# Two pairs of lookahead in a mixing loop, its additions in the heads' phase, and a routing table built in quarters

**Profiler page.** One profiled execution on the slowest core, in us unless ns is written; L12 is line 12 of the kernel. 1 busy time (PEld: TensorE's weight loads), 2 busy tenths in 40 slices (PEclk: granted clock), 3 DMA queues, 4 the chain that ended last, 5 costly groups with the idle time before them and its releaser, 6 DMA issues. The chain is left out here.

```text
span 1875.3 us, 37697 instructions
## 1 busy us (share of the span) xinstructions
PE 1617.8 (86%) x11654; PEld 1414.2 (75%) x11654; DVE 1322.8 (71%) x3538; ACT 875.7 (47%) x2316; POOL 478.3 (26%) x620
## 2 busy tenths in 40 slices
PE   6989379999956999999999999899974389996998
PEld 4768279999956777777787786777853378886998
DVE  6847746666637887887877878878754657774787
ACT  3435345444425484574764855846722433321111
POOL 2423233433322021010120210110001255552343
PEclk9979579999987999999999999999985589998999
DMA  3337332324121112011021120120104033322222
GB/s 120 114 97 257 115 124 88 104 84 133 48 56 38 29 33 56 18 41 43 27 47 28 36 53 23 36 51 21 30 27 152 24 99 110 113 91 57 61 79 58
DMA packets 122973, 132.45 MB, mean 71 GB/s; under 512 B 56484, under 2 KB 103680, under 8 KB 121660
## 3 DMA queue, kind: packets, MB, share of 16 engines
q1 hardware_dynamic: 92578, 71.26, 13.4%
q0 software_dynamic: 23168, 51.22, 9.5%
q10 hardware_dynamic: 7108, 8.70, 1.4%
HBM read 81.75 MB, written 40.18 MB: 65 GB/s over the span
## 5 line engine op out<-in xcount | busy, mean ns | idle before, releaser
L1963 DVE SCALAR_TENSOR_TENSOR mx_xs<-mx_padded,mx_taps,mx_xs 128x228 f32<-128x228 f32 x594 | 232.6, 450 | 17.7 <-ACT mx_xs L1811 9.8
L1450 PE MATMUL x_ps_up<-x_rowsT_hi,x_up_hi 128*128 128x256 f32 (+1 forms) x668 | 194.8, 292 | 11.5 <-issue 5.8
L1450 PE MATMUL x_ps_up<-x_rowsT_lo,x_up_hi 128*128 128x256 f32 (+1 forms) x668 | 190.2, 285 | 0.0
L1450 PE MATMUL x_ps_up<-x_rowsT_hi,x_up_lo 128*128 128x256 f32 (+1 forms) x668 | 189.5, 284 | 0.0
L2153 PE MATMUL mx_ps_out<-w_out,mx_zs 128*114 128x256 f32 x704 | 174.5, 391 | 3.8 <-DVE mx_zs L2037 3.8
L2144 PE MATMUL mx_ps_fm<-mx_att_block,mx_vals 114*64 114x114 f32 x1408 | 165.4, 390 | 7.4 <-ACT mx_att_block L1792 4.1
L1736 POOL TENSOR_TENSOR mx_mark<-mx_mark 1x1 f32<-1x1 f32 x11 | 4.9, 445 | 642.2 <-DVE mx_index L1860 563.1
L1838 ACT ACTIVATE mx_y<-mx_zs 128x456 f32<-128x456 f32 x88 | 50.2, 581 | 239.3 <-DVE mx_zs L2037 239.3
L2153 PEld LDWEIGHTS mx_ps_out<-w_out,mx_zs 128*114 128x114 f32 x704 | 118.1, 177 | 56.2 <-issue 28.0
L1461 PE MATMUL x_ps_down<-x_down_hi,x_inner_hi 128*128 128x256 f32 (+1 forms) x518 | 153.0, 295 | 4.5 <-DVE x_inner_lo L1404 2.5
L1363 ACT ACTIVATE x_act_out<-x_ps_up,x_up_bias 128x256 f32<-128x256 f32 x184 | 87.9, 478 | 144.3 <-PE x_ps_up L1450 144.3
(11 more groups left out here) (350 smaller groups left out, 4827.3 us busy)
## 6 DMA issues: line engine op xcount, KB each, us to landing
expert_rows<-x_result SPq DMA_DIRECT2D x48, 256.0 KB, 2.4
expert_rows<-at_zeros SPq DMA_DIRECT2D x9, 1024.0 KB, 7.8
mx_att_block<-mx_att SPq DMA_DIRECT2D x198, 45.1 KB
tk_patches<-in_patches SPq DMA_DIRECT2D x22, 342.0 KB
x_up_raw<-in_w_in POOLq DMA_DIRECT2D x7, 1024.0 KB
x_down_raw<-in_w_out POOLq DMA_DIRECT2D x7, 1024.0 KB
lam_rows<-mx_level_parts SPq DMA_DIRECT2D x22, 228.0 KB
at_raw<-in_in_proj SPq DMA_DIRECT2D x9, 512.0 KB, 5.8
```

The costliest lines, as they stand in the source:

```text
L1450: ins = pe.matmul(out, wt[p][:, u, k, m * 128:m * 128 + w], xt[:, k, :], start=(k == 0 and c == 0), stop=(k == KE - 1 and c == 2))
L1963: v.scalar_tensor_tensor(dst, padded[:, n % RING, :, c:c + SEQ], taps[:, n, c:c + 1], dst, ALU.mult, ALU.add).then_inc(conv_step if c < TA ...
```

**Starting point.**

- time, median of 3 runs: 1874.64 us (1873.72 to 1878.31)
- profiled execution, its own time: 1877.1 us
- span of the profile: 1875.3 us
- granted TensorE clock, mean of the span: 0.914
- busy: PE, DVE, ACT, POOL: 1617.8, 1322.8, 875.7, 478.3 us
- mixing, first to last turn: about 582 to 1404 us of the span, some 75 us a pair
- PE busy in a window of 75 us in mixing: 69.7 to 70.6 us, granted clock 0.95 to 0.98
- holders written (`L1139`), first and second routing: at 244.6 us and at 1503.0 us
- taps, L1963: 594 instructions, 450 ns each
- additions L1866 and L1869, a tile: 0.48 us each

**Reference program.**

```python
h = h + ffn0(_layernorm(h))            # top 2 of 8 experts: routing, then experts
h = h + _L1_attn_ref(_layernorm(h))    # mixing
h = h + ffn1(_layernorm(h))            # routing again
# _L1_attn_ref, one sequence:
zxbcdtdl = hidden_states @ in_proj_w.T + in_proj_b
xBC = silu(sum(xp[:, i:i + T, :] * conv_w[:, i] for i in range(4)))   # the taps
dt = softplus(dt + dt_bias)
lam = softplus(L * dl)
att = qk * decay * lam_ts
y = einsum('bhts,bshp->bthp', att, x * dt[..., None]) + x * D
yz = y * silu(z)
y = yz * rsqrt(mean(yz * yz) + EPS) * norm_w
return y @ out_proj_w.T + out_proj_b
```

**Modification.** In mixing the stream rows, `ahead`, get two buffers, and rows are loaded, gathered and added two pairs ahead. The additions and moments leave the taps and go to the end of the heads' phase: tile 0 behind group 6, tile 1 around the last sum of squares. The root of the next pair now starts with the first taps. `dtl` and `grown` get tiles of their own, as `gathered` is now filled during their lifetime. The gather is issued behind the transposes of the pair before. VectorE's and SyncE's loops hold two pairs a turn, four turns, and the last three pairs stand behind the loop; before the loop, two pairs are prepared. In routing the halves' table is made in quarters, in turn with the rows' tables, ScalarE multiplies three quarters and VectorE the last, and ScalarE's wait for the store of the hidden rows moves behind its multiplications.

Cut: the declarations and TensorE's waits for the new semaphore of the last quarter, `stream_in` as a list, and renamings in the heads' phase.

```diff
@@ -991,15 +995,15 @@
             if scores_in is not None:
                 for part in range(SPLITS):
                     split_part(part)
+            act.wait_ge(tokens_ready, 1)
+            for quarter in range(3):
+                c, z = divmod(quarter, 2)
+                act.wait_ge(hot_step, quarter + 1)
+                for t in range(z * SPAN, (z + 1) * SPAN):
+                    ins = act.activation(half_token[:, c, t, :], half_token[:, c, t, :].bitcast(F32), ACT.Copy, scale=token[:, t:t + 1])
+                ins.then_inc(hot_ready, 1)
             if not load_hidden:
                 act.wait_ge(hidden_out, 16)
-            act.wait_ge(tokens_ready, 1)
-            for c in range(2):
-                act.wait_ge(hot_step, c + 1)
-                for t in range(NT):
-                    ins = act.activation(half_token[:, c, t, :], half_token[:, c, t, :].bitcast(F32), ACT.Copy, scale=token[:, t:t + 1])
-                    if t in (SPAN - 1, NT - 1):
-                        ins.then_inc(hot_ready, 1)
 
         @block.vector
         def _(v):
...
@@ -1126,15 +1130,27 @@
             def tile_rows(x, n):
                 return x.unsqueeze(2).broadcast_to([R, x.shape[1], n])
 
-            for c in range(2):
-                v.tensor_tensor(half_token[:, c], count_up[:, 0:HALVES].unsqueeze(1).broadcast_to([R, NT, HALVES]),
-                                tile_rows(half_f[:, c, :], HALVES), ALU.is_equal).then_inc(hot_step, 1)
-            for c in range(2):
-                for z in range(2):
-                    if c == 1:
-                        v.wait_ge(row_used, z + 1)
-                    v.tensor_tensor(row_hot[:, z], count_up[:, :].unsqueeze(1).broadcast_to([R, SPAN, 128]),
-                                    tile_rows(row_f[:, c, z * SPAN:(z + 1) * SPAN], 128), ALU.is_equal).then_inc(row_ready, 1)
+            def half_hot(c, z):
+                part = slice(z * SPAN, (z + 1) * SPAN)
+                return v.tensor_tensor(half_token[:, c, part], count_up[:, 0:HALVES].unsqueeze(1).broadcast_to([R, SPAN, HALVES]),
+                                       tile_rows(half_f[:, c, part], HALVES), ALU.is_equal)
+            def row_of(c, z):
+                v.tensor_tensor(row_hot[:, z], count_up[:, :].unsqueeze(1).broadcast_to([R, SPAN, 128]),
+                                tile_rows(row_f[:, c, z * SPAN:(z + 1) * SPAN], 128), ALU.is_equal).then_inc(row_ready, 1)
+            half_hot(0, 0).then_inc(hot_step, 1)
+            row_of(0, 0)
+            half_hot(0, 1).then_inc(hot_step, 1)
+            half_hot(1, 0).then_inc(hot_step, 1)
+            row_of(0, 1)
+            step(half_hot(1, 1))
+            v.wait_ge(tokens_ready, 1)
+            v.tensor_tensor(half_token[:, 1, SPAN:], half_token[:, 1, SPAN:].bitcast(F32), tile_rows(token[:, SPAN:], HALVES),
+                            ALU.mult).then_inc(last_hot_ready, 1)
+            for z in range(2):
+                v.wait_ge(row_used, z + 1)
+                row_of(1, z)
...
-        ahead = sb("ahead", [R, 2, E])
+        ahead = sb("ahead", [R, 2, 2, E])
...
-        dtl, grown = (gathered[:, b].rearrange("p c e -> p (c e)").rearrange("p (t c) -> p t c", t=2) for b in range(2))
+        dtl = sb("dtl", [R, 2, DTL])
+        grown = sb("grown", [R, 2, DTL])
...
 
-            def turn(i, last):
-                if not last:
+            def turn(i, p, more=True, last=False):
+                if more:
 
                     sp.wait_ge(residual_ready, i + 1)
-                    front_load(i + 1)
...
+            with sp.Fori(0, (PAIRS - 3) // 2) as k:
+                for p in range(2):
+                    turn(2 * k + p, p)
+            turn(PAIRS - 3, 0)
+            turn(PAIRS - 2, 1, more=False)
+            turn(PAIRS - 1, 0, more=False, last=True)
             sp.wait_ge(result_stored, 16 * (PAIRS + 1))
 
...
 
-            def turn(i, last):
-
-                pool.wait_ge(ahead_ready, 2 * i + 2)
-                if not last:
-                    pool.wait_ge(index_ready, i + 2)
+            def marker(n):
+                pool.wait_ge(marked, n)
+                pool.tensor_tensor(mark[:, 1:2], mark[:, 0:1], mark[:, 0:1], ALU.add).then_inc(marked, 1)
+            def turn(i, more):
 
                 pool.wait_ge(lam_stored, 32 * i + 32)
 
                 pool.wait_ge(out_read, i + 1)
-                pool.wait_ge(marked, i + 1)
-                pool.tensor_tensor(mark[:, 1:2], mark[:, 0:1], mark[:, 0:1], ALU.add).then_inc(marked, 1)
-                if not last:
-                    front_gather(i + 1)
+                marker(2 * i + 2)
 
                 for h in range(2):
                     for p in range(2):
...
+                    pool.wait_ge(turned_ready, i + 2)
+                    marker(2 * i + 3)
+                    front_gather(i + 2)
 
             pool.wait_ge(index_ready, 1)
             front_gather(0)
...
             pool.tensor_tensor(first_bias[:, :], fm_bias[:, 0:CONV_TILES], taps[:, :, TAPS - 1], ALU.mult).then_inc(first_bias_ready, 1)
+            pool.wait_ge(index_ready, 2)
+            pool.wait_ge(turned_ready, 1)
+            marker(1)
+            front_gather(1)
             pool.wait_ge(zero_filled, 2)
             for p in range(2):
                 pool.dma_start(total_of[LROWS + p * SPT:LROWS + (p + 1) * SPT], io["block_of"].rearrange("(b t) (c s) -> b t c s", b=SPT, c=SPT)[:, 0]).then_inc(own_cast, 16)
-            with pool.Fori(0, PAIRS - 1) as i:
-                turn(i, False)
-            turn(PAIRS - 1, True)
+            with pool.Fori(0, PAIRS - 2) as i:
+                turn(i, True)
+            turn(PAIRS - 2, False)
+            pool.sem_inc(marked, 1)
+            turn(PAIRS - 1, False)
 
         @block.scalar
...
 
                 v.tensor_copy(index[:, :, :], slots[:, :, bass.ds(2 * i, 2)].rearrange("p c h -> p h c")).then_inc(index_ready, 1)
 
-            def front_shares(i, tiles):
-                v.wait_ge(stream_in, 16 * i + 16)
-                for h in tiles:
-                    v.wait_ge(gather_done[h][0], 16 * i + 16)
-                    step(v.scalar_tensor_tensor(ahead[:, h, :], gathered[:, h, 0, :], shares[:, 0, bass.ds(2 * i + h, 1)],
-                                                ahead[:, h, :], ALU.mult, ALU.add))
-                    v.wait_ge(gather_done[h][1], 16 * i + 16)
-                    v.scalar_tensor_tensor(ahead[:, h, :], gathered[:, h, 1, :], shares[:, 1, bass.ds(2 * i + h, 1)],
-                                           ahead[:, h, :], ALU.mult, ALU.add).then_inc(ahead_ready, 1)
-                    v.wait_ge(ahead_ready, 2 * i + h + 1)
-                    moments(v, step, ahead[:, h, :], stats[:, h], mv[:, h, :]).then_inc(moments_ready, 1)
+            def front_shares(i, k, p, h):
+                v.wait_ge(stream_in[p], 16 * k + 16)
+                v.wait_ge(gather_done[h][0], 16 * i + 16)
+                step(v.scalar_tensor_tensor(ahead[:, p, h, :], gathered[:, h, 0, :], shares[:, 0, bass.ds(2 * i + h, 1)],
+                                            ahead[:, p, h, :], ALU.mult, ALU.add))
+                v.wait_ge(gather_done[h][1], 16 * i + 16)
...
 
-            SHARES_AFTER = 8
-
-            def turn(i, last):
+            NORMED_AFTER = 8
+            def turn(i, k, p, more=True, last=False):
                 v.tensor_copy(dt_now[:, :, :], soft[:, :, 0:HEADS]).then_inc(dt_copied, 1)
                 v.wait_ge(out_read, i + 1)
-                v.tensor_tensor(residual[:, :, :], ahead[:, :, :], out_bias[:, :].unsqueeze(1).broadcast_to([R, 2, E]),
+                v.tensor_tensor(residual[:, :, :], ahead[:, p, :, :], out_bias[:, :].unsqueeze(1).broadcast_to([R, 2, E]),
                                 ALU.add).then_inc(residual_ready, 1)
-                if not last:
-                    front(i + 1)
+                if more:
+                    front(i + 2)
 
                 def taps_of(n, c):
 
@@ -1964,21 +1994,18 @@
                                            ALU.mult, ALU.add).then_inc(conv_step if c < TAPS - 2 else conv_done, 1)
 
                 root = iter(())
+                if not last:
+                    v.wait_ge(moments_ready, 2 * i + 4)
+                    root = front_root(i + 1)
                 for n in range(0, CONV_TILES, 2):
                     for c in range(TAPS - 1):
                         taps_of(n, c)
                         next(root, None)
                         taps_of(n + 1, c)
                         next(root, None)
-                    if n in (SHARES_AFTER - 2, SHARES_AFTER) and not last:
-
-                        front_shares(i + 1, [int(n == SHARES_AFTER)])
-                    if n == SHARES_AFTER and not last:
-                        v.wait_ge(moments_ready, 2 * i + 4)
-                        root = front_root(i + 1)
-                    if n == SHARES_AFTER + 6 and not last:
+                    if n == NORMED_AFTER and not last:
...
```

(106 more changed lines are left out.)

**Estimate beforehand.** Mixing was taken as bound by TensorE's waits for ScalarE, behind VectorE's taps and loop edges. Mixing's 14.5 us and routing's 3 made 17.5, taken as 16: 1858.5 us from 1874.6, range 1850 to 1868.

**Outcome.** New time over old: 0.9835, so faster.

The kernel after took 1843.27 us (median of 4 runs, 1841.56 to 1847.0) beside 1874.18 us for the kernel before; the ratio is 0.9835, with a 95% interval of 0.9812 to 0.9857. That is 30.9 us less, where 16 had been predicted, and outside the predicted range.

A forecast was written before the change was run, and what follows sets the result against it.

The forecast's parts named there:

- mixing's sum: Mixing stage: 12 + 7 gained, less 2 and 2.5 in deductions, about 14.5 us less.
- The wait at the loop's edge: Mixing, TensorE's first wait of a pair: gone with six of nine VectorE loop edges, 1.15 us each, 7 us less.
- The wait from the additions between the taps: Mixing, TensorE's second wait of a pair: gone in all ten pairs that have it, about 12 us less.
- The two deductions: Mixing: additions in the heads' phase cost 0.25 us a pair, 2 us; preparing one more pair beforehand costs TensorE 2.5 us.
- One wait's price: Mixing: TensorE's waits for ScalarE's read of the projection banks, 18.7 us in 16 waits, about 1.17 us each.
- Routing, said to be worth 3 us: Both routings: with quarters, TensorE's quarters start earlier, about 2.5 us less in the first and 0.7 in the second.
- The cut from 17.5 to 16 us: Whole kernel: the summed gain of 17.5 us was lowered to 16 for what is not seen.
- The feared case: Heads' phase: additions delay last sum of squares and product by 3.5 us in nine pairs, about 1891 us; slower given 0.04.

The follow-up runs named there:

- additions in the taps, loop (both versions): Kernel after with additions and moments back between the taps, four gather waits at a pair's start (1867.45 us) or in the heads' phase of the pair before (1868.5 us).

**Why the prediction was wrong.**

The waits were named rightly, and mixing's sum was mis-sized: 14.5 us less was forecast for it, and it gave 25.4 of the 30.0 us between the two spans. The main cause of the 30.9 us: with the additions and moments out of the taps, and six of nine jumps back of VectorE's loop gone, VectorE no longer holds up ScalarE's reads of the projection banks, so TensorE loses its two waits in a pair. The projections went from 27.1 to 24.1 us in a pair, and to 25.3 in the three pairs that still begin at a jump back.

- **The wait at the loop's edge, said to be worth 1.15 us at six edges, 7 us.** An edge is a jump back of VectorE's loop, where VectorE stands about 2.1 us. The cause was right: with only the loop changed to two pairs the kernel took 1866.39 us beside 1873.63, with one of the two waits gone from every second pair. The price was too small: 7.2 us for five edges, and 5.4 us more for the last three when VectorE's loop was written out, so 1.45 to 1.8 us an edge and some 9 us for six.
- **The wait from the additions between the taps, said to be worth 12 us.** This step failed most. Pairs without an edge took 72.9 us with the two-pair loop alone and 71.3 in the kernel after, pairs at an edge 74.4 and 72.9: 1.5 us in nine pairs, 13.6 us, where 1.17 us a pair had been taken, less 0.25 for the heads' phase. The first pair fell from 76.2 to 73.4 us, another 2.9, where one wait of 1.17 us had been taken. Before, its additions had also waited 0.56 and 1.39 us for the gathers in the midst of the taps:

```profile
596.03 0.48 DVE L1866 SCALAR_TENSOR_TENSOR mx_ahead<-mx_gathered,shares,mx_ahead 114x256 f32<-114x256 f32 x1 [0.56 <-DMA mx_gathered<-expert_rows,mx_index]
597.90 0.48 DVE L1869 SCALAR_TENSOR_TENSOR mx_ahead<-mx_gathered,shares,mx_ahead 114x256 f32<-114x256 f32 x1 [1.39 <-DMA mx_gathered<-expert_rows,mx_index]
```

  With the additions in the taps but the rows gathered two pairs ahead the first pair took 73.6 to 73.8 us, so most of the 2.9 us come with the earlier gathers and not with the place of the additions. Together that makes 16.5 us. Put back between the taps in a program without a loop, the additions, with the root and normalizing that follow them, cost 10.5 us (1848.38 against 1837.84 us): there a pair has 1.15 us of it and the wait shows 0.8 us of idle and not 1.17. In two kernels that had the additions in the taps and kept the loop, the wait was 1.17 to 1.32 us in the loop's pairs without an edge and 0.79 us in the pairs behind the loop. So their price depends on whether the pair is run in a loop; why is not shown.
- **The two deductions, 2 us for the heads' phase and 2.5 us ahead of the first pair.** The second never came. The setup grew by only 0.4 us up to TensorE's first projection; VectorE's taps then begin 5.6 us behind it where they began 2.6 us behind it before, and TensorE, which runs the first 5 us of this pair at a granted clock of 0.5 (1.2 GHz) in both kernels, after an idle stretch of some 28 us ahead of the transposes, and is four banks ahead, has no wait in this pair's projections. I had charged a delay of VectorE to TensorE without asking how much of it the four banks take up. Whether the first deduction came stays open, and it is contained in the 13.6 us above. The additions and moments take 3.1 us a pair. From the first matmul of the heads to the next pair the mean went from 34.2 to 34.4 us, 2.0 us in nine pairs, most of it in the three pairs at an edge, and TensorE's waits for the last product went from 3.8 to 5.0 us in eleven pairs; but in the two programs without a loop it was 34.3 us with them in it and without them.
- **One wait's price, read as the idle time of 1.17 us.** That was a part of the error under both waits. TensorE's timeline of the kernel before:

```profile
1110.36 0.27 PE L2113 MATMUL mx_ps_fm<-mx_normedT_hi,w_lo 128*128 128x228 f32 x1
1111.80 0.37 PE L2113 MATMUL mx_ps_decay<-mx_normedT_hi,w_hi 128*128 128x228 f32 x1 [1.17 <-ACT mx_xs L1811]
1112.01 0.27 PE L2113 MATMUL mx_ps_decay<-mx_normedT_lo,w_hi 128*128 128x228 f32 x1
1112.12 0.28 PE L2113 MATMUL mx_ps_decay<-mx_normedT_hi,w_lo 128*128 128x228 f32 x1
```

  Undisturbed, these matmuls start 0.11 us apart, though each is shown as 0.27 us long. Across the wait the starts are 1.44 us apart, and the next start follows 0.21 us later: 1.33 + 0.10 = 1.43 us are lost, not 1.17. Fifteen such waits went in pairs 2 to 10 (nine from the additions, six from the edges), so the 0.26 us each are 3.9 us of the miss. The Trainium skill (Perfetto Trace Analysis, Summary: the profiler window per engine type) says that TensorE's reported end is an estimate, not an observation; the spacing of 0.11 us under durations of 0.27 agrees with that.
- **Routing, said to be worth 3 us.** With the old routing put back the kernel after took 3.2 us more in the median, with overlapping runs; the traces show 3.8 us against that kernel and 4.3 against the kernel before. This term held.
- **The cut from 17.5 to 16 us "for what is not seen"** only widened the miss.

With the terms as measured: 9 for the edges, 16.5 for the additions and their gathers, 3.2 for routing, less 0.2 (setup and last pair), is 28.5 of 30.9 us. The other 2.4 us are not assigned to a part; runs of one kernel scatter by 1.5 to 9 us from lowest to highest. The feared case, additions that hold up the last sum of squares by their full length, did not occur: in each of the first ten pairs of both traces TensorE starts the sums 0.22 us behind the start of its last product matmul, and the longest heads' phase is 0.7 us over the mean of the others.

**What to carry to other kernels.**

Price a wait of TensorE by the starts of its instructions on either side and not by the idle time that is shown, and price work moved to another phase by the slack of its consumer there: here 3.1 us a pair fitted into idle time of VectorE and cost TensorE between nothing and 0.2 us. Where a short loop's edge stands at the head of a chain that bounds the next phase, fewer edges pay by themselves: in this kernel six of nine gave some 9 us with no arithmetic saved. Before a change in a loop is judged by one run, look at the engine's waits for issue behind the edge, since a different order of instructions can bring one of 3 us with it.

**What the runs showed of the hardware.**

An edge of VectorE's loop over pairs, a jump back to its start, costs 2.1 to 2.4 us of waiting for issue in every kernel here that has one. In the two kernels that had the additions in the taps and kept the loop, a second such wait of 3.0 to 3.4 us follows after two instructions, at each of their three edges; no other kernel has it. The third part of the profile's page counts the packets of instructions:

| kernel | packets of q14 | edges with a wait for issue | second wait |
|---|---|---|---|
| before | 83 | 9 | none |
| after | 62 | 3 | none |
| after, with the old routing | 62 | 3 | none |
| two-pair loop alone | 68 | 4 | none |
| no loop | 50 | 0 | none |
| additions in the taps, loop (both versions) | 65 | 3 | 3 |
| additions in the taps, no loop | 51 | 0 | none |

Each edge goes with about four packets more ((62 - 50) / 3 = 4, (83 - 50) / 9 = 3.7, (68 - 50) / 4 = 4.5), and where the second wait was seen with 4.7 ((65 - 51) / 3). That fits instructions being fetched again behind a jump back. The count does not tell the second wait apart, as 4.5 went without one.

The Trainium skill (Runtime: NRT & Kernel Launch, Instruction fetch mechanics) says that instructions are prefetched in sequence and in blocks, and that "Branching breaks sequential prefetch", so that a jump to a block not held waits for a DMA. The packet counts and the 2.1 us agree with it. That the second wait comes from where the loop's body lies against such a block is a guess and was not tried; a kernel with the body shifted alone would have to show it.
